# Decoder layer on eight cores: query, key and value biases as high and low float32r rows, and matmuls on zeros at the first cross shift row

## The edit

The three biases and a chunk selector arrive as 4-row inputs. VectorE makes rows of alternating high and low parts from them (`split_bias`), GpSimd copies the selector, and one float32r product of 512 columns adds the bias behind each query and key projection (`bias_last`); each half of the values gets one float32r product of 2 rows. `hold_chain` puts pairs of products of zeros in the queue at the first cross shift row, 16 in all, behind the fourth copy of rotation input (`C.plain`). Beside that, many instructions change places in the queues of all engines; the cut below shows the start of GpSimd's and the parts of TensorE's.

```diff
-    qkv_bias = sb("qkv_bias", [1, 3, E], F32)
-    ones = sb("ones", [1, E], F32)
+    bias_low = sb("bias_low", [2 * EC, 1], F32)
+    bias_in, chunks_in = (rot[0:2 * EC, i] for i in range(2))
+    bias_rows, chunk_sel = (part[0:2 * EC].rearrange("p r c n -> p (r c n)") for part in aT)
+    bias_hi = xs[0][0][0:2 * EC].rearrange("p c n -> p (c n)")
...
         nc.gpsimd.memset(minus_half[:], -0.5).then_inc(s_set, 1)
-        pool.wait_ge(s_set, 1)
-        nc.gpsimd.memset(ones[:], 1.0).then_inc(s_ones, 1)
-        masks()
-        sw.split_low(pool, nc.gpsimd, "wo")
         zero_values(S, 0)
         zero_values(S, 1)
+        masks()
+        pool.wait_ge(s_set, 1)
+        pool.wait_ge(s_bias, 32)
+        nc.gpsimd.tensor_copy(chunk_sel, chunks_in).then_inc(s_sel, 1)
+        sw.split_low(pool, nc.gpsimd, "wo")
+        ctx_input(0)
         out_bias(S, 0)
-        ctx_input(0)
+        cw.split_low(pool, nc.gpsimd, "wq")
         ctx_input(1)
+        out_bias(S, 1)
         cw.split_low(pool, nc.gpsimd, "wk")
+        cw.split_low(pool, nc.gpsimd, "wv")
         fw.split_low(pool, nc.gpsimd, "wg", 0)
-        cw.split_low(pool, nc.gpsimd, "wv")
         fw.split_low(pool, nc.gpsimd, "wg", 1)
+        by_cos(0)
+        inverse_deviation(S, 0, 0)
...
-        act.dma_start(qkv_bias[:], a["qkv_bias"]).then_inc(s_bias, 16)
+        act.dma_start(rot[0:2 * EC, 0:2], a["bias_in"]).then_inc(s_bias, 16)
+        act.dma_start(bias_low[:], a["bias_low"]).then_inc(s_bias, 16)
...
+        def split_bias():
+
+            dve.wait_ge(s_bias, 32)
+            nc.vector.tensor_copy(bias_hi, bias_in).then_inc(s_bias_hi, 1)
+            dve.wait_ge(s_bias_hi, 1)
+            nc.vector.scalar_tensor_tensor(bias_rows, bias_hi.bitcast(F32), bias_low[:], bias_in,
+                                           ALU.mult, ALU.add).then_inc(s_bias_rows, 1)
...
         nc.vector.memset(zeros[:], 0.0).then_inc(s_zero, 1)
+        split_bias()
         angles()
         low(0, 0, 0)
         low(0, 0, 1)
@@ -981,38 +994,38 @@
         third_copy(dve, nc.vector, S, 0, 0)
         low(0, 1, 0)
         low(0, 1, 1)
+        third_copy(dve, nc.vector, S, 0, 1)
         spread_q(S, 0, 0)
+        low(0, 1, 2)
         spread_q(S, 0, 1)
...
-        def bias_first(t, o):
-
-            for ch in range(EC):
-                nc.tensor.matmul(proj_bank(t, o)[:, bass.ts(ch, TOK)], qkv_bias[0:1, o, bass.ts(ch, P)], ones[:],
-                                 start=ch == 0, stop=False, skip_group_check=True)
+        def hold_chain(n):
+
+            pe.wait_ge(C.plain, 2 * NT)
+            for _ in range(n):
+                nc.tensor.matmul(psJ[1][:].rearrange("p (k n) -> p k n", n=P), zeros[:],
+                                 zeros[:].rearrange("p (k n) -> p k n", k=1).to_broadcast([P, 512 // P, P]),
+                                 start=True, stop=True, skip_group_check=True)
 
         def project_raw(t, o):
             n = "wk" if o else "wq"
@@ -1177,16 +1192,22 @@
             w = s_raw[n]
             for ch in range(EC):
                 for k in range(EC):
-                    last = nc.tensor.matmul(proj_bank(t, o)[:, bass.ts(ch, TOK)], w[:, k, bass.ts(ch, P)],
-                                            x_raw[t][:, k], start=False, stop=k == EC - 1, skip_group_check=True)
-            last.then_inc(S.qkproj[o], 1)
+                    nc.tensor.matmul(proj_bank(t, o)[:, bass.ts(ch, TOK)], w[:, k, bass.ts(ch, P)],
+                                     x_raw[t][:, k], start=ch == k == 0, stop=False, skip_group_check=True)
+
+        def bias_last(t, o):
+            if t == o == 0:
+                pe.wait_ge(s_bias_rows, 1)
+                pe.wait_ge(s_sel, 1)
+            nc.tensor.matmul(proj_bank(t, o)[:], bias_rows[:, bass.ts(o, P)], chunk_sel,
+                             start=False, stop=True, skip_group_check=True).then_inc(S.qkproj[o], 1)
 
         def project_v_raw(t, prs=range(NP)):
             pe.wait_ge(s_x[t], 16)
             pe.wait_ge(s_w["wv"], 16)
             for pr in prs:
-                nc.tensor.matmul(value_bank[t][:, bass.ts(pr, E)], ones[0:1, 0:P], qkv_bias[0:1, 2], start=pr == 0, stop=False,
-                                 skip_group_check=True)
+                nc.tensor.matmul(value_bank[t][:, bass.ts(pr, E)], chunk_sel[0:2, 0:P], bias_rows[0:2, E:2 * E],
+                                 start=pr == 0, stop=False, skip_group_check=True)
...
-        pe.wait_ge(s_bias, 16)
-        pe.wait_ge(s_ones, 1)
-        bias_first(0, 0)
         project_raw(0, 0)
-        bias_first(0, 1)
+        bias_last(0, 0)
         project_raw(0, 1)
-        bias_first(1, 0)
+        bias_last(0, 1)
         project_raw(1, 0)
-        hold_clock(2)
-        bias_first(1, 1)
+        bias_last(1, 0)
         project_raw(1, 1)
+        bias_last(1, 1)
+        hold_clock(2)
         hold_clock(2)
         max_scores(S, 0, 0)
         hold_clock(2)
...
         hold_clock(2)
         transpose_maxima(C, 0)
+        hold_chain(2)
+        hold_chain(2)
+        hold_chain(2)
+        hold_chain(2)
+        hold_chain(2)
         hold_clock(2)
         scores(C, 0, 0)
         scores(C, 0, 1)
+        hold_chain(2)
         scores(C, 0, 2)
         attend(C, 0, 0)
         scores(C, 0, 3)
         attend(C, 0, 1)
+        hold_chain(2)
+        hold_chain(2)
         max_scores(C, 1, 0)
         max_scores(C, 1, 1)
         scores(C, 0, 4)
         attend(C, 0, 2)
...
-    a["qkv_bias"] = copy(np.stack([grouped(g["L0_attn_bq"]), grouped(g["L0_attn_bk"]), g["L0_attn_bv"]])[None])
+    in_rows = np.repeat(np.concatenate([grouped(g["L0_attn_bq"]).reshape(EC, P), grouped(g["L0_attn_bk"]).reshape(EC, P),
+                                        copy(np.broadcast_to(g["L0_attn_bv"], (EC, E)))], 1), 2, axis=0)
+    chunk_of, low_row = np.arange(2 * EC)[:, None] // 2, np.arange(2 * EC)[:, None] % 2
+    a["bias_in"] = copy(np.stack([in_rows, (chunk_of == np.arange(512)[None] // TOK).astype(np.float32)], 1))
+    a["bias_low"] = copy(-low_row.astype(np.float32))
```

More of the change, by code:

```diff
@@ L272, in build @@
     s_bias = sem("qkv_bias_loaded")
-    s_ones = sem("ones_set")
+    s_bias_hi, s_bias_rows, s_sel = sem("bias_high"), sem("bias_rows_made"), sem("chunk_selector")
     s_first = sem("first_activations")
@@ L463, in _ @@
         load_rows(C, 0, 1)
+        load_ffn_down(1)
         move_rows(C, 1, 1)
-        load_ffn_down(1)
         shift_row(C, 0)
@@ L536, in _ @@
         nc.gpsimd.memset(minus_half[:], -0.5).then_inc(s_set, 1)
-        pool.wait_ge(s_set, 1)
-        nc.gpsimd.memset(ones[:], 1.0).then_inc(s_ones, 1)
-        masks()
-        sw.split_low(pool, nc.gpsimd, "wo")
         zero_values(S, 0)
         zero_values(S, 1)
+        masks()
[4 more added lines that the diff above has]
+        ctx_input(0)
         out_bias(S, 0)
-        ctx_input(0)
+        cw.split_low(pool, nc.gpsimd, "wq")
         ctx_input(1)
+        out_bias(S, 1)
         cw.split_low(pool, nc.gpsimd, "wk")
+        cw.split_low(pool, nc.gpsimd, "wv")
         fw.split_low(pool, nc.gpsimd, "wg", 0)
-        cw.split_low(pool, nc.gpsimd, "wv")
         fw.split_low(pool, nc.gpsimd, "wg", 1)
+        by_cos(0)
+        inverse_deviation(S, 0, 0)
         cw.split_low(pool, nc.gpsimd, "wo")
-        by_cos(0)
+        inverse_deviation(S, 0, 1)
         zero_values(C, 0)
[L553 to L556, removed]
         by_cos(1)
-        zero_values(C, 1)
+        by_cos(2)
+        inverse_deviation(S, 1, 0)
+        inverse_deviation(S, 1, 1)
         for done in (*S.qkproj, S.vproj):
@@ L563, in _ @@
             .then_inc(C.const_rows, 16)
-        by_cos(2)
-        inverse_deviation(S, 1, 0)
-        inverse_deviation(S, 1, 1)
+        zero_values(C, 1)
         by_cos(3)
@@ L573, in _ @@
         inverse_deviation(C, 0, 1)
+        hidden_low(0, 0)
         inverse_deviation(C, 1, 0)
-        hidden_low(0, 0)
+        inverse_deviation(C, 1, 1)
         hidden_low(0, 1)
-        inverse_deviation(C, 1, 1)
         hidden_low(0, 2)
@@ L581, in _ @@
         hidden_low(1, 1)
+        inverse_deviation(F, 0, 0)
         hidden_low(1, 2)
-        inverse_deviation(F, 0, 0)
         inverse_deviation(F, 0, 1)
@@ L700, in _ @@
         high(0, 1, 0)
-        act.wait_ge(s_angle, 9)
-        nc.scalar.activation(angle[:, 3], angle[:, 0], ACT.Sin, scale=rope_cols[:, 1:2]).then_inc(s_sines, 1)
         high(0, 1, 1)
@@ L705, in _ @@
         high(0, 1, 3)
+        act.wait_ge(s_angle, 9)
+        nc.scalar.activation(angle[:, 3], angle[:, 0], ACT.Sin, scale=rope_cols[:, 1:2]).then_inc(s_sines, 1)
+        nc.scalar.activation(angle[:, 2], angle[:, 2], ACT.Sin).then_inc(s_sines, 1)
         high(1, 0, 0)
         high(1, 0, 1)
-        nc.scalar.activation(angle[:, 2], angle[:, 2], ACT.Sin).then_inc(s_sines, 1)
-        nc.scalar.activation(first_act[:, 1:2], minus_half[:], ACT.Exp).then_inc(s_first, 1)
+        cw.split_high(act, "wk")
         high(1, 0, 2)
```

(122 more changed lines are left out.)

## The computation

```python
q, k, v = x @ Wq.T + bq, x @ Wk.T + bk, x @ Wv.T + bv      # 16 heads of 16, E = 256
scores = q k^T / 4 - slopes * |i - j|, causal              # 64 tokens a sequence
x = layernorm(x + softmax(scores) @ v @ Wo.T + bo)
q = rope(x @ Wq_x) ; k, v = split(ctx @ Wkv) ; k = rope(k) # 32 heads of 8, ctx of 128
x = layernorm(x + softmax(q k^T / sqrt(8)) @ v @ Wout + bout)
x = layernorm(x + (silu(x @ Wg.T) * (x @ Wu.T)) @ Wd.T)    # 1024 hidden
```

## Where the time went without the edit

| | |
|---|---|
| time, median of 3 | 146.63 us (146.5 to 146.77) |
| the profiled execution | 146.5 us, span of its slowest core 144.9 us |
| spans and granted clocks, cores 0 to 3 | 142.6 us 0.963; 142.8 us 0.973; 144.8 us 0.960; 142.5 us 0.974 |
| cores 4 to 7 | 144.9 us 0.951; 144.9 us 0.940; 144.7 us 0.958; 142.9 us 0.973 |
| busy on core 5 | TensorE 89%, VectorE 64%, ScalarE 48%, GpSimd 36% |
| chain that ended last | TensorE 66%, VectorE 13%, issue 10% |

### Its profile

One profiled execution on the slowest core, in us unless ns is written; L12 is line 12 of the kernel. 1 busy time (PEld: TensorE's weight loads), 2 busy tenths in 40 slices (PEclk: granted clock), 3 DMA queues, 4 the chain that ended last, 5 costly groups with the idle time before them and its releaser, 6 DMA issues.

```text
span 144.9 us, 3896 instructions; the slowest of 8 cores (142.5 to 144.9 us)
## 1 busy us (share of the span) xinstructions
PE 129.6 (89%) x1295; PEld 100.6 (69%) x1295; DVE 93.2 (64%) x196; ACT 69.2 (48%) x112; POOL 52.4 (36%) x62
## 2 busy tenths in 40 slices
PE   5999999999999995999817999899999999999930
PEld 2477655557875853775316977488999999999930
DVE  0249999965578978979977547535454633227871
ACT  0338893599664655980089414177332223143100
POOL 1030008899979671009000660020004802025521
PEclk9999999999999999689995559999999999999995
DMA  3998079077311157000040000000000000000022
GB/s 96 192 275 302 16 158 261 33 226 208 116 44 48 64 141 147 7 0 0 5 112 6 5 0 0 9 0 5 0 5 0 0 0 7 0 2 0 5 72 75
DMA packets 4451, 9.57 MB, mean 66 GB/s; under 512 B 1138, under 2 KB 2290, under 8 KB 4163
## 3 DMA queue, kind: packets, MB, share of 16 engines
q1 hardware_dynamic: 4208, 9.13, 22.9%
q10 hardware_dynamic: 191, 0.18, 0.7%
q0 software_dynamic: 32, 0.01, 0.0%
HBM read 8.18 MB, written 1.08 MB: 64 GB/s over the span
## 4 chain that ended last, share of the span: by engine, by line
PE 66%; DVE 13%; issue 10%; ACT 3%; DMA 2%; POOL 1%; DVEq 1%; POOLq 1%; ACTq 0%; SPq 0%
PE scores L1163 9%; PE pv L1297 6%; PE max_scores L1156 5%; PE max_scores L1248 4%; PE max_scores L1157 4%; PE max_scores L1158 4%; PE scores L1278 4%; PE chain L1156 3%; PE chain L1180 3%; PE chain L1158 3%; PE chain L1157 3%; DMA q<-maxima_t 2%; DVE rot L828 2%; PE pv L1191 1%; PE scores L1191 1%
## 5 line engine op out<-in xcount | busy, mean ns | idle before, releaser
L1163 PE MATMUL scores<-zeros 128*128 128x512 bf16 x75 | 22.2, 416 | 1.5 <-DVE zeros L975 1.5
L867 DVE TENSOR_REDUCE maxima<-max_scores 128x8 f32<-128x512 f32 x23 | 15.1, 687 | 7.6 <-PE max_scores L1248 7.4
L645 ACT ACTIVATE probs<-scores 128x512 f32<-128x512 f32 x24 | 13.9, 594 | 12.3 <-PE scores L1278 11.8
L527 POOL TENSOR_TENSOR rstd<-rstd,minus_half 128x1 f32<-128x1 f32 x12 | 7.1, 593 | 30.3 <-DVE rstd L921 29.5
L1297 PE MATMUL pv<-values,probs 128*64 128x64 f32 x384 | 16.8, 243 | 0.0
L1297 PEld LDWEIGHTS pv<-values,probs 128*64 128x64 f32 x384 | 15.3, 156 | 1.3 <-issue 0.9
L533 POOL TENSOR_TENSOR attn_w_then_hidden<-s_k,attn_w_then_hidden 128x512 fp32r<-128x512 f32 x7 | 9.0, 1289 | 15.4 <-ACT attn_w_then_hidden L685 15.4
L685 ACT ACTIVATE attn_w_then_hidden<-s_k 128x512 fp32r<-128x512 f32 x8 | 5.0, 631 | 13.6 <-DVE s_k L948 13.6
L1163 PEld LDWEIGHTS scores<-zeros 128*128 128x128 bf16 x75 | 6.5, 104 | 6.9 <-issue 3.6
L1278 PE MATMUL scores<-q,x_k 97*64 97x256 f16 x64 | 7.2, 312 | 4.0 <-DMA q<-maxima_t 2.9
L86 POOL TENSOR_TENSOR f_wd_lo<-probs,f_wd_hi 128x1024 fp32r<-128x1024 f32 x2 | 4.7, 2354 | 12.3 <-ACT f_wd_hi L78 12.3
(11 more groups left out here) (192 smaller groups left out, 372.7 us busy)
## 6 DMA issues: line engine op xcount, KB each, us to landing
probs<-in_late_w SPq DMA_DIRECT2D x2, 512.0 KB, 8.4
q<-in_f_wg SPq DMA_DIRECT2D x1, 1024.0 KB, 7.0
q<-in_f_wu SPq DMA_DIRECT2D x1, 1024.0 KB, 7.1
probs<-in_f_wd SPq DMA_DIRECT2D x2, 512.0 KB, 4.8
x_k<-in_x_T SPq DMA_DIRECT2D x2, 256.0 KB, 5.5
stream<-in_x_tok SPq DMA_DIRECT2D x1, 512.0 KB, 9.4
cos_sin<-cos_sin_table SPq DMA_DIRECT2D x1, 512.0 KB, 7.7
k_split_parts<-k SPq DMA_DIRECT2D x4, 128.0 KB
```

What stands on the lines that cost most here:

```text
L527: nc.gpsimd.tensor_tensor(rstd[:, t, pr:pr + 1], rstd[:, t, pr:pr + 1], minus_half[:], ALU.pow).then_inc(L.rstd, 1)
L645: nc.scalar.activation(PT[pr][:, bass.ts(x, 512)], psX[k % 2][:], ACT.Exp).then_inc(L.exp, 1)
L867: nc.vector.tensor_reduce(mx[t][:, bass.ts(m, 8)], max_banks(L, t)[m % len(max_banks(L, t))][:].rearrange("p (c k) -> p c k", k=SEQ), AX_X ...
L1163: nc.tensor.matmul(psX[1][:].rearrange("p (k n) -> p k n", n=P), zeros[:], zeros[:].rearrange("p (k n) -> p k n", k=1).to_broadcast([P, 51 ...
```

## Measured

The kernel now needs 1.3% more time.

The changed kernel takes 148.75 us (median of 6 runs, 147.46 to 149.47); the kernel before, timed beside it, 146.73 us. The ratio is 1.0133, with a 95% interval of 1.0081 to 1.0185: slower by 1.3%, about 2.0 us. In some executions the cores of one die (four of the eight) run at a lower clock, as in one of the four with the selector moved ahead, which took 154.32 us; these count in the medians and ranges given here, and not in the ratios. Forecast were 144.4 us and a range of 142.0 to 146.4 us.

The account below looks back on a forecast made before the run. VectorE's low parts were taken to limit the opening's gain, and its reductions to bind after the cross shift row's clock gain. From 146.6 us: +0.5 opening, -2.4 zeros, -0.3 moves gives 144.4 us, range 142.0 to 146.4 us.

Parts of the forecast that it names:

- The new wait: Opening: first bias matmul, due at about 8.9 us, waits for the selector copy until about 11.5 us; first bank 2.1 us later.
- strongest rival: Opening: 2.6 us TensorE pause lowers the clock, float32 projections take twice 1.92 us, zeros give back half: 147.2 us; slower 0.12.
- VectorE hides the queries' and keys' part: 16 to 20 us: VectorE, busy 3.85 of 4 us on low parts, mostly hides 2.5 us saved on TensorE.
- The 1.6 us of the values: Opening: four value biases drop from 0.62 to 0.21 us each on TensorE; this 1.6 us should arrive as gain.
- The zeros at the cross shift row: Cross shift row, 70 to 84 us: sixteen added matmuls fill mostly idle queue time and hold the clock at 1.00; 2.4 us gained.
- The moved instructions: Shift row: VectorE's low parts no longer stand ahead of it; the many moves count as 0.3 us gained.
- the opening: Opening: 2.1 us later first bank less the values' 1.6 us makes it 0.5 us longer.

## Review

### Why the prediction of a faster kernel was wrong

The change made the kernel 2.0 us slower because the first bias product waits for GpSimd's copy of the chunk selector, and that copy stands in GpSimd's queue behind the mask casts, whose input lands late. With that one call moved ahead of the casts the changed kernel took 142.96 us instead of 148.75 us, that is 2.6% below the kernel before instead of 1.3% above it. The rest of the change, taken together, is a gain.

- **The new wait was seen, and sized at 2.1 us; the first bank came 3.5 us later, and with what followed the place of the copy is worth 5.8 us.** The prediction let the first query bank end 2.1 us later, at about 11.5 us. That is the end of the copy: the product itself (0.43 us) was left out. The end of the first projection was put at 8.9 us; on core 5 the bias products that now go away started at 6.44 us and the projection takes 1.92 us, which makes 8.4 us, so the pause was read too short as well. In the profiled execution the first bias product starts between 11.8 us (cores 3 and 7) and 14.1 us (core 1), and TensorE stands for 2.6 to 5.9 us; the first bank is done at 13.2 us in the mean of the cores, where it was 9.8 us. The landing was read off one core, the earliest: in the kernel before, the mask cast starts at 9.54 us on core 5, but at 10.2 to 10.5 us on the seven others, and after the change at 9.7 to 12.0 us. The time is that of the slowest core, so the latest landing was the row to take.
- **The fall of the clock was left to the other side of the forecast, and it was the usual case.** The prediction named it as its strongest rival (147.2 us, with the zeros giving back only half) and gave "slower" 0.12; both parts of that rival came true, and its time was still 1.5 us too low. Behind the pause the clock fell to 0.50 (1.2 GHz) on seven of the eight cores. Eight projection instructions then took 3.7 us instead of 1.9 us, twice over on core 0. With 16 products of zeros laid into the pause the kernel took 146.71 us, 1.8 us less, though the wait remained and two cores still fell, so some 1.8 us of the 5.8 us, or more, is the clock. The Trainium skill, page "TensorE: Matmul & The Clock Gate", section "What's actually happening", has the array at half rate when it has been idle and at full rate when it has been busy; the rows of core 0 agree (4.82 us idle, then 0.50), while core 7 was idle for 2.55 us and kept 1.00. The kernel before already held the evidence: on core 5 TensorE's pauses of 2.38 us (to 74.75 us) and 1.16 us (to 76.54 us) stand just ahead of a granted clock of 0.50.
- **"VectorE hides the queries' and keys' part" cuts both ways.** The prediction discounted the gain of the queries' and keys' products because VectorE's low parts follow them. But the low parts cannot start before the first bank is done, so a late first bank is passed on: the first maxima scores start 4.9 us later in the mean of the cores (24.8 against 19.9 us). On core 7, which kept its clock, TensorE waited 1.94 us for VectorE there. On six of the seven cores at the low clock VectorE was no longer the limit: on core 0 TensorE was busy 12.74 of 12.75 us from the first bias product to those scores, VectorE 9.53 us, so that the slow projections came last.
- **The 1.6 us of the values did not arrive as a gain of that size.** With only the biases changed and the selector first, the ratio to the kernel before was 0.996 (0.9916 to 1.0004), some 0.6 us and not clear of none. The small product takes 0.31 us instead of the estimated 0.21 us, so 1.2 us leave TensorE there. And on five of eight cores a copy of VectorE at 22 us, which now started while GpSimd was at work, took 1.38 to 2.50 us; each time it ended some 0.55 us behind the end of a GpSimd memset of 1.1 us. On the three other cores and in the kernel before it started ahead of GpSimd's operation and took 0.69 us. The Trainium skill, page "SBUF — State Buffer", section "SBUF: two separate sides", has VectorE, in its two-port modes, and GpSimd share a pair of ports that the one that starts first holds for its whole instruction; the stretched copy agrees with it (2.50 us behind GpSimd, 0.69 us ahead of it). That the port is the cause was not isolated by a run.
- **The zeros at the cross shift row were right in mechanism, and their size holds only for the old order.** Forecast were 2.4 us; added alone to the kernel before they kept the clock at 1.00 there and gave a ratio of 0.9836 (0.9801 to 0.987), which is 2.4 us. In the new order, which the forecast was about, taking them out again (with the selector first) costs 1.2 us: a ratio of 0.982 (0.9764 to 0.9877) against 0.9738 (0.9712 to 0.9765).
- **The moved instructions were taken at 0.3 us and are worth about 2.1 us.** The new order without the zeros, selector first, has a ratio of 0.982, the old order with the same biases 0.996; the two were timed on different chips, each beside the kernel before. The clearest of the moves in the trace is that of GpSimd's memsets of the value buffers, from 23 us to the idle start (1.1 us): in the new order with the selector first the same VectorE copy takes 0.67 or 0.68 us on all cores. In the changed kernel as it was timed the copy met GpSimd's work again on six cores and took 0.74 to 1.04 us. How the 2.1 us divide among the many moves stays open.

The parts, from the ratios times 146.7 us: biases -0.6, moves -2.1, zeros -1.2, place of the selector copy +5.8; together +1.9. Each part is the difference between two kernels on one way from the kernel before to the changed one, so the sum must come out and is no check; on other ways the parts differ (zeros 2.4, place of the copy 4.2 us). Against the forecast the opening, put at +0.5 us, is +5.2 us (+5.8 - 0.6), which is the step that failed; the zeros gave 1.2 us less than forecast and the moves 1.8 us more, and that these two errors partly cancel is luck.

### What to carry to other kernels

When an operand moves to another engine's queue, its price is when that queue reaches it: read what stands ahead of it, and the latest landing over all cores, not that of the core shown. A small preparation for the first product belongs ahead of anything that waits for a large or late load. A new pause of TensorE has to be priced twice, as delay and as what follows at the lower clock, above all where all that follows hangs on the product that waits.

### What the runs showed of the hardware that was not expected

- The length of a pause alone does not tell whether the clock falls. In the profiled execution of the change core 7 stood for 2.55 us and kept 1.00; with the pause filled by zeros, core 5 stood for 1.79 us and fell. One and the same wait of 1.94 to 2.04 us near 60 us was followed by a fall on two cores before the change and on seven after it.
- Loads of the same size and order land at times that differ by over 2 us between the cores of one execution (mask casts from 9.7 to 12.0 us). From 8 to 12 us the DMA engines were busy all the time on every core (share 0.99 to 1.03). Why the load lands later on some cores was not tried.
- A float16 copy of VectorE, 32x2048, took 0.69 us when it started ahead of GpSimd's operation, and up to 2.50 us when it started while an elementwise operation of GpSimd ran and a memset followed.
